# Two Mamba branches and a gated FFN: loads of the first front reordered under an own signal, and a second place for its conv taps

## The diff under test

The load of x for branch 0 now comes first, then in_w of branch 0, then the conv weights and biases of both branches; x, in_w and these have their signals in s_x, and s_w_first for the last five. All other small loads follow under s_w_small (14 of them), x of branch 1 among them under its own. TensorE starts on s_w_first; VectorE scales the conv weights first and signals s_conv_w, on which ScalarE starts. The exp of A_log and the waits for the rest stand just before the projection to dt, B and C. In the first front, blocks 1 and 3 keep their taps in dd (unused there until later) and blocks 0 and 2 in tmp4, and the taps of block b wait for the sum of block b-2.

```diff
@@ -230,6 +230,8 @@
         misc = ctx.enter_context(nc.psum_tensor("misc", [P, MISC, T], F32))
 
         s_w_small = sem("small_weights_loaded")
+        s_w_first = sem("first_weights_loaded")
+        s_conv_w = sem("conv_weights_scaled")
         s_prep = sem("small_weights_scaled")
         s_a = sem("A_exponentiated")
         s_zero = sem("carry_and_halo_zeroed")
@@ -306,6 +308,10 @@
         def early(c, n):
             return isinstance(c, int) and c < n
 
+        def tap_place(c, b):
+            return dd[:, :, :, :].rearrange("p a w t -> p (a w) t") if early(c, 0) and b % 2 else tmp4
         def parts_at(c, hh):
             return parts_of(2 if not isinstance(c, int) else c, hh, CH)
 
@@ -318,15 +324,29 @@
                 (in_w, in_wT, "(k p) e -> p k e"), (xproj_w, xproj_wT, "(k p) e -> p k e"),
                 (out_w, out_wT, "(k p) e -> p k e"), (conv_ws, conv_w, "(k p) e -> p k e"),
             ]
-            for q in (1, 0):
+            def load_x(q):
                 sp.dma_start(x_in[:, q, :, :], xT[q, :, 0:T].rearrange("(k p) t -> p k t", p=P)).then_inc(s_x[q], 16)
+            def load_small(q, dst, src, how, signal):
+                sp.dma_start(dst[:, q, :, :], src[q].rearrange(how, p=P)).then_inc(signal, 16)
+            load_x(0)
+            load_small(0, *small[0], s_w_first)
             for q in range(NQ):
-                for dst, src, how in small:
-                    sp.dma_start(dst[:, q, :, :], src[q].rearrange(how, p=P)).then_inc(s_w_small, 16)
+                load_small(q, *small[3], s_w_first)
+                sp.dma_start(conv_bs[:, q, :], conv_b[q]).then_inc(s_w_first, 16)
+            load_small(0, *small[1], s_w_small)
+            for q in range(NQ):
                 sp.dma_start(dt_w[HP * q:HP * q + R, :], dt_wT[q]).then_inc(s_w_small, 16)
-                for dst, src in ((conv_bs, conv_b), (dt_bs, dt_b), (d_skip, Dp)):
+                for dst, src in ((dt_bs, dt_b), (d_skip, Dp)):
                     sp.dma_start(dst[:, q, :], src[q]).then_inc(s_w_small, 16)
             sp.dma_start(a_neg[:, :, :, :], A_log).then_inc(s_w_small, 16)
+            load_small(1, *small[0], s_w_small)
+            load_x(1)
+            load_small(1, *small[1], s_w_small)
+            for q in range(NQ):
+                load_small(q, *small[2], s_w_small)
             sp.dma_start(ident[:, :], ident_in).then_inc(s_w_small, 16)
             sp.dma_start(fold[:, :], fold_in).then_inc(s_w_small, 16)
             sp.dma_start(res[:, :, :], x[0:T, :].rearrange("(b p) f -> p b f", p=P)).then_inc(s_res, 16)
@@ -456,8 +476,7 @@
 
         @block.tensor
         def _(pe):
-            pe.wait_ge(s_prep, 1)
-            pe.wait_ge(s_w_small, 16 * (2 * 8 + 3))
+            pe.wait_ge(s_w_first, 16 * 5)
 
             def mm(out_, lhsT, rhs, k, n):
                 return nc.tensor.matmul(out_, lhsT, rhs, start=(k == 0), stop=(k == n - 1), skip_group_check=True)
@@ -503,6 +522,9 @@
 
                 def xproj():
                     j = job("P")
+                    if early(c, 0):
+                        pe.wait_ge(s_prep, 1)
+                        pe.wait_ge(s_w_small, 16 * 14)
                     pe.wait_ge(s_xc, 4 * un + 4)
                     for k in range(DT):
                         last = mm(misc[HP * qn:HP * (qn + 1), j.bank, :], xproj_w[:, qn, k, :], xc[:, qn, k, :], k, DT)
@@ -591,9 +613,7 @@
 
         @block.scalar
         def _(act):
-            act.wait_ge(s_w_small, 16 * (2 * 8 + 3))
-            nc.scalar.activation(a_neg[:, :, :, :], a_neg[:, :, :, :], ACT.Exp).then_inc(s_a, 1)
-            act.wait_ge(s_prep, 1)
+            act.wait_ge(s_conv_w, 1)
             act.wait_ge(s_zero, 6 + NF)
 
             def save_carry(u, q, k):
@@ -632,14 +652,15 @@
 
                 def taps(b, ks):
                     n = 4 * un + b
+                    place = tap_place(c, b)
                     if ks[0] == 0:
                         act.wait_ge(s_halo, n + 1)
-                        if not (early(c, 0) and b == 0):
-                            act.wait_ge(s_conv, n)
+                        if not (early(c, 0) and b < 2):
+                            act.wait_ge(s_conv, n - 1 if early(c, 0) else n)
                         if b == 0 and not early(c, 0):
                             freed(act, MiscJob(*((c, 0) if hh else (c - 1, 1)), "D3", CH))
                     for k in ks:
-                        nc.scalar.activation(tmp4[:, k, :], xh[:, b % 2, k:k + T], ACT.Identity,
+                        nc.scalar.activation(place[:, k, :], xh[:, b % 2, k:k + T], ACT.Identity,
                                              bias=conv_bs[:, qn, b:b + 1] if k == TAPS - 1 else 0.0,
                                              scale=conv_ws[:, qn, b, k:k + 1]).then_inc(s_taps, 1)
 
@@ -651,6 +672,11 @@
                     nc.scalar.activation(xc[:, qn, b, :], xh[:, b % 2, 0:T], ACT.Tanh).then_inc(s_xth, 1)
                     act.wait_ge(s_xth, n + 1)
                     nc.scalar.activation(xc[:, qn, b, :], xc[:, qn, b, :], ACT.Identity, bias=1.0).then_inc(s_xth1, 1)
+                def weights_exp():
+                    act.wait_ge(s_w_small, 16 * 14)
+                    nc.scalar.activation(a_neg[:, :, :, :], a_neg[:, :, :, :], ACT.Exp).then_inc(s_a, 1)
+                    act.wait_ge(s_prep, 1)
 
                 def dt_b_c_out():
                     j = MiscJob(c, hh, "P", CH)
@@ -739,6 +765,8 @@
                                 taps(b, (0, 1))
                             if TAP_TICK[b] + 1 == k:
                                 taps(b, (2, 3))
+                        if k == P_TICK and early(c, 0):
+                            weights_exp()
                         if k == P_TICK + 1:
                             dt_b_c_out()
                         for b in range(4):
@@ -821,9 +849,10 @@
                 def conv_add(b):
                     n = 4 * un + b
                     pool.wait_ge(s_taps, TAPS * (n + 1))
-                    nc.gpsimd.tensor_tensor(tmp4[:, 0:2, :], tmp4[:, 0:2, :], tmp4[:, 2:4, :], ALU.add).then_inc(s_pairs, 1)
+                    place = tap_place(c, b)
+                    nc.gpsimd.tensor_tensor(place[:, 0:2, :], place[:, 0:2, :], place[:, 2:4, :], ALU.add).then_inc(s_pairs, 1)
                     pool.wait_ge(s_pairs, n + 1)
-                    nc.gpsimd.tensor_tensor(xh[:, b % 2, 0:T], tmp4[:, 0, :], tmp4[:, 1, :], ALU.add).then_inc(s_conv, 1)
+                    nc.gpsimd.tensor_tensor(xh[:, b % 2, 0:T], place[:, 0, :], place[:, 1, :], ALU.add).then_inc(s_conv, 1)
 
                 def xc_silu(b):
                     n = 4 * un + b
@@ -879,10 +908,11 @@
 
         @block.vector
         def _(dve):
-            dve.wait_ge(s_w_small, 16 * (2 * 8 + 3))
+            dve.wait_ge(s_w_first, 16 * 5)
+            nc.vector.tensor_scalar(conv_ws[:, :, :, :], conv_ws[:, :, :, :], 0.5, None, ALU.mult)
+            nc.vector.tensor_scalar(conv_bs[:, :, :], conv_bs[:, :, :], 0.5, None, ALU.mult).then_inc(s_conv_w, 1)
+            dve.wait_ge(s_w_small, 16 * 14)
             nc.vector.tensor_scalar(in_w[:, :, :, DI:], in_w[:, :, :, DI:], 0.5, None, ALU.mult)
-            nc.vector.tensor_scalar(conv_ws[:, :, :, :], conv_ws[:, :, :, :], 0.5, None, ALU.mult)
-            nc.vector.tensor_scalar(conv_bs[:, :, :], conv_bs[:, :, :], 0.5, None, ALU.mult)
             dve.wait_ge(s_a, 1)
             nc.vector.tensor_scalar(a_neg[:, :, :, :], a_neg[:, :, :, :], -1.0, None, ALU.mult).then_inc(s_prep, 1)
             dve.wait_ge(s_zero, 6 + NF)
```

## The computation

```python
xz = einsum('bld,ed->ble', x, in_w)            # 256 -> 2 x 512
xh, z = split(xz, 2)
xc = silu(conv4(xh) + conv_b)                  # 4 taps over time, one filter for each channel
dt, B, C = split(xc @ xproj_w.T, [32, 48])
delta = softplus(dt @ dt_w.T + dt_b)
A = -exp(A_log)                                # 512 channels x 16 states
h = h * exp(delta * A) + delta * B * xc        # scan over time
y = (sum(h * C) + xc * D) * silu(z)
branch = y @ out_w.T
x = layernorm(x + concat(branch_1, branch_2))
x = layernorm(x + (silu(x @ w_gate.T) * (x @ w_up.T)) @ w_down.T)
```

## Where the time went without the edit

| | value |
|---|---|
| median of three runs | 4770.08 us |
| the profiled execution's own time | 4769.01 us |
| its span in the profile | 4767.1 us |
| mean granted TensorE clock | 0.901 of full |
| busy: TensorE / VectorE / ScalarE / GpSimd | 78% / 91% / 62% / 80% |

### Profiler output for the unedited kernel

One profiled execution on the slowest core, in us unless ns is written; L12 is line 12 of the kernel. 1 busy time (PEld: TensorE's weight loads), 2 busy tenths in 40 slices (PEclk: granted clock), 3 DMA queues, 4 the chain that ended last, 5 costly groups with the idle time before them and its releaser, 6 DMA issues.

```text
span 4767.1 us, 60207 instructions
## 1 busy us (share of the span) xinstructions
PE 3723.7 (78%) x14592; PEld 2106.0 (44%) x14592; DVE 4329.8 (91%) x4525; ACT 2941.4 (62%) x6242; POOL 3801.6 (80%) x2316
## 2 busy tenths in 40 slices
PE   2446978878797887978788697887879788797878
PEld 0113534445353544535445353544535354453555
DVE  2999999999999999999999999999999999999951
ACT  4566666666666667666666766666666666766521
POOL 4888888798887888888888888878888888888731
PEclk6677989989898998989999898998989899898989
DMA  4544545554444544445454454555445455444522
GB/s 131 165 130 134 157 137 157 155 159 131 143 148 137 166 148 138 142 146 152 142 169 141 127 158 138 147 158 162 130 128 156 135 158 152 148 137 143 156 77 75
DMA packets 332317, 680.80 MB, mean 143 GB/s; under 512 B 86848, under 2 KB 88128, under 8 KB 331904
## 3 DMA queue, kind: packets, MB, share of 16 engines
q1 hardware_dynamic: 331904, 676.19, 48.0%
HBM read 583.58 MB, written 92.27 MB: 142 GB/s over the span
## 4 chain that ended last, share of the span: by engine, by line
PE 34%; DVE 26%; POOL 17%; issue 12%; SPq 5%; ACT 4%; DMA 2%; DVEq 1%; POOLq 0%; ACTq 0%
PE misc L463 31%; DVE dA L927 13%; POOL states L812 10%; DVE states L937 7%; POOL tmp L824 3%; PE y L463 3%; SPq L395 2%; DMA gate_up_w<-gu_scratch 1%; SPq L376 1%; ACT dA L619 1%; POOL xc L831 1%; DVE misc L973 1%; DVE misc L966 1%; DVE hid L959 1%; ACT tmp L642 1%
## 5 line engine op out<-in xcount | busy, mean ns | idle before, releaser
L812 POOL TENSOR_TENSOR states<-dd_rep,b_rep 128x1024 f32<-128x1024 f32 x1024 | 2404.8, 2361 | 488.0 <-PE y L463 486.4
L927 DVE TENSOR_TENSOR_SCAN dA<-dA,carry,states 128x512 f32<-128x512 f32 x2048 | 2592.3, 1277 | 90.9 <-ACT dA L619 81.3
L619 ACT ACTIVATE dA<-dd_rep,a_neg 128x512 f32<-128x512 f32 x2048 | 1331.4, 684 | 974.2 <-DVE states L937 918.4
L463 PE MATMUL misc<-xnT,gate_up_w 128*128 128x256 f32 x6144 | 1487.7, 400 | 208.7 <-DVE dd L976 132.8
L463 PEld LDWEIGHTS misc<-xnT,gate_up_w 128*128 128x128 f32 x6144 | 1208.3, 200 | 589.1 <-issue 246.5
L937 DVE TENSOR_TENSOR states<-dA,c_rep 128x1024 f32<-128x1024 f32 x1024 | 1233.2, 1204 | 0.0
L463 PE MATMUL y<-states,fold 128*32 128x512 f32 x4096 | 569.3, 679 | 548.6 <-DVE states L937 548.6
L463 PE MATMUL misc<-down_w,hid 128*128 128x512 f32 x1536 | 681.2, 595 | 20.7 <-DVE hid L959 20.7
L463 PE MATMUL misc<-x_in,in_w 128*128 128x512 f32 x1024 | 530.7, 646 | 98.6 <-ACT xnT L714 56.8
L463 PEld LDWEIGHTS y<-states,fold 128*32 128x32 f32 x4096 | 115.8, 118 | 884.9 <-issue 615.1
L463 PEld LDWEIGHTS misc<-down_w,hid 128*128 128x128 f32 x1536 | 288.0, 190 | 390.7 <-issue 385.1
(11 more groups left out here) (63 smaller groups left out, 2954.9 us busy)
## 6 DMA issues: line engine op xcount, KB each, us to landing
dd_rep<-dd_scratch SPq DMA_DIRECT2D x4096, 64.0 KB, 2.1
gate_up_w<-gu_scratch SPq DMA_DIRECT2D x384, 512.0 KB, 4.1
dd_scratch<-dd SPq DMA_DIRECT2D x128, 512.0 KB, 5.2
b_rep<-bc_scratch SPq DMA_DIRECT2D x256, 128.0 KB, 2.8
c_rep<-bc_scratch SPq DMA_DIRECT2D x256, 128.0 KB, 3.2
x_in<-xT_dram SPq DMA_DIRECT2D x32, 512.0 KB, 5.2
res<-x_dram SPq DMA_DIRECT2D x16, 1024.0 KB, 5.4
out_dram<-xn SPq DMA_DIRECT2D x16, 1024.0 KB, 4.4
```

The costliest lines, as they stand in the source:

```text
L463: return nc.tensor.matmul(out_, lhsT, rhs, start=(k == 0), stop=(k == n - 1), skip_group_check=True)
L619: nc.scalar.activation(dA[:, k % 2, j, :], dd_rep[:, r, 0, :], ACT.Exp, scale=a_neg[:, hh, BLK * b + r, 2 * p + j:2 * p + j + 1]).then_inc ...
L812: nc.gpsimd.tensor_tensor(states[:, k % SLOTS, :, :], dd_rep[:, r, 1, :].unsqueeze(1).broadcast_to([P, 2, T]), b_rep[:, 2 * p:2 * p + 2, : ...
L927: last = nc.vector.tensor_tensor_scan(dA[:, k % 2, j, :], dA[:, k % 2, j, :], states[:, k % SLOTS, j, :], carry[:, hh, BLK * b + r, n1:n1 ...
```

## A guess before measuring

The prediction took the kernel as latency-bound where the change acts: one unit's front runs alone before any scan. Sum: 4770.1 - 11.0 (TensorE's start) - 1.3 (second temporary) = 4757.8 us, range 4752 to 4763.

## Timing with the edit

The kernel needs nearly the same time, 0.21% less.

The changed kernel takes 4758.06 us (median of 18 runs, 4750.40 to 4766.53) against 4769.45 us for the kernel before in the same sessions (18 runs, 4762.38 to 4780.22). The ratio is 0.9979, with a 95% interval of 0.9972 to 0.9987: 10 us less, between 6 and 13. The medians differ by 11.4 us. The profiled execution of the changed kernel took 4766.53 us, its slowest run of all, with a span of 4764.7 us. So its total can't be set against that of before; its first 100 us can.

What follows compares the result with a forecast made beforehand.

Steps and rivals of the forecast that it cites:

- earlier start of TensorE: At the first front, TensorE waits only for first loads and no scaling, starting at 9.0 not 20.00 us: about 11.0 us less.
- second place of the taps: In the first front, ScalarE does block 1's first two taps before block 0's convolution is added: 1.3 us less, blocks 2-3 nothing.
- Both signs: In the first front, TensorE's earlier start and the second temporary both save time: 11.0 and 1.3 us.
- the last conv load: Before the first front, the fourth conv load is issued near 5 us, takes 5.6, lands near 10.6, sooner with less data ahead.
- The 9.0: TensorE's start in the first front, taken as 9.0 us; a late conv load would cost 1.5 us at most.
- 6.5 us for x and in_w: Branch 0's first loads, put at 1.5 MB, land by 6.5 us, the end of the tenth 0.65 us slice.
- the exp of A and its multiply: Behind the first front's last tanh, about 0.6 us beside 1.3 us of GpSimd work the projection awaits: costs nothing.
- the shift passes to the end: Time saved in the front before the first scan should shift all that follows, the loop being untouched.
- The way to a slower kernel: Earlier start shifts TensorE's work against its clock; mean 0.88 for 0.90 adds 37 us, near 4795; held unlikely, slower 0.03.

## Afterwards

### Why the prediction was right

The forecast was 4757.8 us, from 11.0 us for an earlier start of TensorE and 1.3 us for the second place of the taps; measured were 4758.06 us over 18 runs, ratio 0.9979 (0.9972 to 0.9987) to before. The gain by the ratio is 10 us (6 to 13), and in a second set of runs 13 us (8 to 18), so the forecast of 12.3 lies inside both. Both signs and the sum held: in the trace the first scan comes 12.31 us earlier, 80.85 in place of 93.16 us. Single terms were off, and partly made up for one another; that the total came within 0.3 us is in part luck.

- The main cause is the earlier start of TensorE, 11.2 of the 12.3 us that the first scan gained, and it takes both the new order of the loads and their own signal. TensorE had waited until 20.00 us for all 19 small loads and VectorE's scaling; now it starts at 8.79 us. With loads and signals changed but one place for the taps, the kernel took 4757.54 us, ratio 0.9966 (0.9955 to 0.9978): the gain is there without the second place. With the new order but the old signal and waits TensorE started at 21.89 us and the ratio was 1.0005 (0.9996 to 1.0014). With the new signals but the old order it started at 17.60 us, and the ratio was 0.9990 (0.9981 to 0.9999). There it waited for the conv loads of branch 1 too, which its first front doesn't use; those of branch 0 had landed by about 11.9 us. What a signal for branch 0's loads alone would give in the old order was not run.
- The start was forecast at 9.0 us and came at 8.79: 11.2 us gained for 11.0. That the last conv load would release TensorE was right. The 9.0 itself had no sum: it was taken between 6.5 us for x and in_w and 10.6 us for that load, and both were off. x and in_w are 1.57 MB and not 1.5, and in_w landed at about 7.4 us. The last conv load was to be issued near 5 us and land 5.6 us later; it was issued at 3.61 and landed after 5.14 us. So the path was right, and the close figure was a good guess. The matmuls themselves need only x and in_w, so TensorE still waits some 1.4 us for conv weights that only VectorE and ScalarE use; no kernel without that wait was run.
- The second place was to bring 1.3 us, in block 1 alone. It brought 1.21 us (changed kernel against the same without it) and 1.28 us (the kernel before with the second place added and nothing else, with 0.41 us of slower matmuls taken out). Up to the tanh of block 0 the changed kernel gained 1.30 us by it (10.96 us from TensorE's start, 12.26 without it). Some of that goes again to a cost that the sum left out: VectorE's scaling of in_w now runs beside GpSimd's multiply of block 0, and from that tanh to the next it is 6.47 us in place of 6.38, in a second profiled execution of the changed kernel 6.67. From tanh to tanh of blocks 1, 2 and 3 it is 7.6 us with it and without. In the total it can't be seen: the second place added to the kernel before gave a ratio of 0.9997 (0.9988 to 1.0005).
- Left out of the sum was that TensorE's matmuls take another time from one execution to the next. The stretch from the start to the projection shrank by 0.78 us and not by 1.2, since the first four took 3.80 us, not 3.39. The change is not the cause: in all seven other profiled executions they took 3.79 or 3.80 us, even where TensorE started at 19.87 us as before, so the one of before was the quick one. The other way, behind the projection 0.32 us came back, where its eight took 5.27 us, not 5.67. The two nearly cancel here, which is luck. In the kernel with loads and signals changed but one place for the taps they did not: the eight took 6.56 us at a granted clock of 0.50, and the first scan gained 10.17 us only.
- That the exp of A and its multiply cost nothing behind the last tanh held by the time, not by its reason. The exp and the multiply were to take about 0.6 us and end long before GpSimd; they took 1.51 us (42.66 to 44.17), since VectorE was held up by GpSimd, and the multiply ended last and released the projection. That cost some 0.04 us: from GpSimd's end to the projection it is 0.18 us (44.09 to 44.27) in place of 0.14.
- That the shift passes to the end was taken for granted, and it was the open point once the first profiled pair ended only 2.4 us apart. The changed kernel held back by 21.7 us of extra loads had its first scan 21.86 us later and a ratio of 1.0015 (1.0006 to 1.0023) to before, some 17 us above the changed kernel's (20 us against its second set). A second set of runs of the change gave 4756.03 us, ratio 0.9973 (0.9963 to 0.9984). So most of it passes, and all of it as far as these intervals tell; how much of it, if any, is taken back stays open by a few us.
- The way to a slower kernel, a mean granted clock of 0.88, did not come: the changed kernel's 18 runs had 0.896 to 0.901, and the profiled execution of before 0.901.

### What to carry to other kernels

Work that runs alone at the start was worth about its latency here, so ask what the first instruction truly needs. An own signal brings its full gain only if its loads are also issued first (2.4 us of 11.2 at the start of TensorE without that), and a new order only if something waits on less than all. Judge such a change by where the first loop step starts, a number of one trace: the changed kernel twice gave 80.85 and 80.72 us, but the matmuls on the way there scatter by up to 1.5 us (5.03 to 6.56 us for the eight of the projection). Judge the whole time by many runs. The second buffer brought nothing past the first instruction in the program's order that waits for the same result.

### What the runs showed of the hardware

A small VectorE operation stood still while GpSimd worked. The multiply of A (128 by 128 elements) took 0.22 us in the kernel before, with GpSimd idle. In the changed kernel's timeline it takes 1.19 us, and so it does in all four other kernels and executions where it comes beside that multiply:

```profile
42.83 1.26 POOL L860 TENSOR_TENSOR xc<-xc,xh 128x512 f32<-128x512 f32 x1 [1.40 <-ACT xc L674]
42.98 1.19 DVE L917 TENSOR_SCALAR a_neg<-a_neg 128x128 f32<-128x128 f32 x1 [21.55 <-ACT a_neg L678]
```

```profile
19.73 0.22 DVE L887 TENSOR_SCALAR a_neg<-a_neg 128x128 f32<-128x128 f32 x1
```

The second fence is the kernel before. GpSimd began at 42.83 and ended at 44.09, VectorE began 0.15 us behind it and ended at 44.17: the time of the block shows as a long instruction, not as a wait. It goes the other way too. In the changed kernel VectorE's scaling of in_w runs from 20.20 to 21.43 us, and GpSimd's multiply of block 0, which began within it, took longer than the same one in the kernel with the second place alone, where no scaling runs beside it:

```profile
21.12 1.43 POOL L860 TENSOR_TENSOR xc<-xc,xh 128x512 f32<-128x512 f32 x1 [1.40 <-ACT xc L674]
```

```profile
32.20 1.27 POOL L836 TENSOR_TENSOR xc<-xc,xh 128x512 f32<-128x512 f32 x1 [1.40 <-ACT xc L657]
```

In the second profiled execution of the changed kernel the scaling began 0.72 us before GpSimd's multiply and not 0.92, and the multiply took 1.63 us; where the scaling had ended before it, with one place for the taps, it took 1.26.

The Trainium skill, page "SBUF — State Buffer", section "Who interferes with whom", has a rule for this: VectorE in a two-port mode, which tensor_scalar can enter, and GpSimd lock a shared pair of ports for a whole instruction, and whoever comes second is blocked. The traces agree, with 1.19 for 0.22 us and 1.43 for 1.27 us.

The first loads ran near what the transfers give at all: 381 to 432 GB/s in the five slices from 3.25 to 6.5 us. The Trainium skill, page "DMA: Bandwidth & Descriptors", section "Where 436 GB/s comes from", puts the ceiling of the ports at 435 GB/s; the trace agrees, with 432 as its highest slice. The same section lets the memory's side, at about 358 GB/s, bind loads from HBM; these five slices lie above it, so for these loads the measurement decides. The 1.57 MB of x and in_w would take about 3.6 us at the highest slice, so little is left in the rate; what is left is the size of the load.

The whole time scatters more than it first seemed: three runs of before lay within 1.9 us, 18 runs within 17.8 us. The loop drifts between executions of the same code; the granted clock averaged 0.896 where the changed kernel took 4766.53 us, and 0.897 where its other profiled execution had a span of 4754.1 us. So the mean clock doesn't explain the difference between these two, and what does was not found.
